# A layer of attention and feed-forward on eight cores: the row statistics of two token blocks, summed on VectorE instead of TensorE

**Profile.** One profiled execution on the slowest core, in us unless ns is written; L12 is line 12 of the kernel. 1 busy time (PEld: TensorE's weight loads), 2 busy tenths in 40 slices (PEclk: granted clock), 3 DMA queues, 4 the chain that ended last, 5 costly groups with the idle time before them and its releaser, 6 DMA issues.

```text
span 3432.5 us, 37954 instructions; the slowest of 8 cores (3416.8 to 3432.5 us)
## 1 busy us (share of the span) xinstructions
PE 3236.9 (94%) x16304; PEld 1564.2 (46%) x16304; DVE 562.1 (16%) x983; ACT 482.8 (14%) x703; POOL 124.5 (4%) x239
## 2 busy tenths in 40 slices
PE   5899999999889999999999999999999999888974
PEld 2357545854444444444444444444444444333431
DVE  2332000043620011000000000000000000111387
ACT  2222100123630000000000000000100000000155
POOL 0000000000000000000000000000000000000000
PEclk9999999999999999999999999999999999999997
DMA  9574463413673443344434455444643345998675
GB/s 157 84 119 69 78 115 70 75 25 126 230 160 68 77 77 74 74 76 81 77 74 98 99 104 104 98 98 100 130 78 74 74 78 105 197 193 193 212 274 208
DMA packets 69574, 386.45 MB, mean 113 GB/s; under 512 B 8096, under 2 KB 8352, under 8 KB 33952
## 3 DMA queue, kind: packets, MB, share of 16 engines
q0 software_dynamic: 33840, 243.35, 40.5%
q1 hardware_dynamic: 35568, 140.66, 11.9%
HBM read 560.21 MB, written 67.11 MB: 183 GB/s over the span
## 4 chain that ended last, share of the span: by engine, by line
PE 81%; DMA 7%; DVE 5%; ACT 3%; issue 3%; DVEq 1%; SPq 0%; ACTq 0%; POOLq 0%
PE psp L554 35%; PE psp L630 24%; PE psp L384 9%; PE psp L393 7%; DMA pb_d<-stb 3%; DMA stb<-pa_d 2%; PE psp L503 2%; PE psp L482 2%; DVE xc L695 1%; DVEq L891 1%; DVE xs L803 1%; ACT ob L1016 1%; PE psp L405 1%; ACT sq L948 1%; DMA bet<-bet_d 1%
## 5 line engine op out<-in xcount | busy, mean ns | idle before, releaser
L554 PE MATMUL psp<-hid,wf 128*128 128x512 bf16 x5120 | 1110.2, 380 | 7.0 <-DMA wf<-Wf 5.8
L630 PE MATMUL psp<-wf,hb 128*128 128x512 bf16 x3456 | 755.1, 381 | 33.8 <-DVE stb L856 32.1
L554 PEld LDWEIGHTS psp<-hid,wf 128*128 128x128 bf16 x5120 | 501.7, 98 | 613.5 <-issue 12.8
L630 PEld LDWEIGHTS psp<-wf,hb 128*128 128x128 bf16 x3456 | 339.0, 98 | 448.6 <-issue 46.3
L847 DVE TENSOR_TENSOR hb<-rl 128x512 bf16<-128x512 bf16 x128 | 54.5, 425 | 1494.9 <-ACT rl L1043 1494.9
L384 PE MATMUL psp<-xc,w 128*128 128x512 bf16 x1024 | 234.2, 391 | 16.1 <-DVE xc L695 16.1
L630 PE MATMUL psp<-wf,moe 128*128 128x512 bf16 x1024 | 222.3, 379 | 1.6 <-DVE hb L847 1.6
L1043 ACT ACTIVATE rl<-psp 128x512 bf16<-128x512 f32 x128 | 76.5, 598 | 918.2 <-PE psp L554 918.2
L676 PE MATMUL psp<-wc,hb 128*128 128x512 bf16 x640 | 149.4, 398 | 26.0 <-DVE pt L867 26.0
L384 PEld LDWEIGHTS psp<-xc,w 128*128 128x128 bf16 x1024 | 100.8, 100 | 149.1 <-issue 36.2
L630 PEld LDWEIGHTS psp<-wf,moe 128*128 128x128 bf16 x1024 | 100.1, 98 | 122.7 <-issue 2.1
(11 more groups left out here) (127 smaller groups left out, 1432.3 us busy)
## 6 DMA issues: line engine op xcount, KB each, us to landing
wf<-Wup POOLq DMA_DIRECT2D x64, 1024.0 KB, 8.5
wf<-Wf POOLq DMA_DIRECT2D x32, 1024.0 KB, 8.6
wf<-WdA POOLq DMA_DIRECT2D x32, 1024.0 KB, 9.4
xc<-xb POOLq DMA_DIRECT2D x16, 1024.0 KB, 34.0
xs<-xn SPq DMA_DIRECT2D x8, 2048.0 KB, 9.3
y_d<-xs SPq DMA_DIRECT2D x8, 2048.0 KB, 7.0
pa_d<-sta SPq DMA_DIRECT2D x64, 256.0 KB, 8.4
stb<-pa_d SPq DMA_DIRECT2D x64, 256.0 KB, 7.4
```

The costliest lines, as they stand in the source:

```text
L554: mm = t.matmul(psp[:, f % 4], w[:, 128 * c:128 * c + 128], x[:, c] if nk == 32 else x[:, c, 512 * h:512 * h + 512], start=(c == 0), stop= ...
L630: mm = t.matmul(psp[:, tc], src[:, c, 128 * tc:128 * tc + 128], w[:, 512 * k:512 * k + 512], start=(is_start and k == 0), stop=(is_stop an ...
```

**Old kernel.**

- time, median of 3 runs: 3645.05 us
- lowest and highest of them: 3432.89 and 3661.69 us
- the profiled execution: 3434.09 us
- its span, slowest core: 3432.5 us
- spans of its eight cores: 3416.8 to 3432.5 us
- granted TensorE clock, by core: 0.976 to 0.981 of full speed
- busy: TensorE (PE) / VectorE (DVE) / ScalarE (ACT): 94% / 16% / 14%
- the first 440 us: DVE, centring of the four blocks (L695): 70.8 us busy

**Task.**

```python
def _layernorm(x, axis=-1, eps=1e-5):
    m = jnp.mean(x, axis=axis, keepdims=True)
    v = jnp.var(x, axis=axis, keepdims=True)
    return (x - m) / jnp.sqrt(v + eps)

x = x + _layernorm(attn(_layernorm(x)))   # attn: q, k, v of width 1024 from Wqkv, softmax(q k / 32) v, Wo
x = x + _layernorm(ffn(_layernorm(x)))    # ffn: relu(x up)**2 down + (top-2 gate sum) * x fc1 expert fc2, layernorm
```

**Patch.** For the two own blocks alone, VectorE sums x over its 32 chunks with two strided reductions (256 tokens each) into `m_rep`, and adds the 32 chunks of squares one by one into `t_rep`. One fp32 matmul with a ones matrix for each of the two then sums over the partitions. On VectorE this work is placed among the last K evictions (block 0) and behind them (block 1). ScalarE makes the squares of block 0 ahead of its V evictions and those of block 1 between its V evictions of j = 2. TensorE makes the two matmuls of block 0 behind step j = 0 of V and those of block 1 in the middle of step j = 3. Some small tiles move to make room for the fp32 ones matrix, which is one more load of 64 KB.

```diff
@@ -411,6 +413,12 @@
                     t.matmul(psp[:, 1], onb[:], sq[e % 2][:, 1], start=False,
                              stop=(e == 15)).then_inc(sq_use, 1)
 
+        def own_stats(bi):
+            t.wait_ge(st_var, bi)
+            t.wait_ge(own_sum, bi - 1)
+            t.matmul(psp[:, 0], onf[:], m_rep[:], start=True, stop=True)
+            t.matmul(psp[:, 1], onf[:], t_rep[:], start=True, stop=True).then_inc(own_mm, 1)
+
         def r_columns(blocks, n_rdy):
             t.wait_ge(r_rdy, n_rdy)
             for k, b in enumerate(blocks):
@@ -432,7 +440,7 @@
             kq_group(o_koth(dc, 2), w1[dc % 5], xc[2])
             kq_group(o_koth(dc, 3), w1[dc % 5], xc[3])
         r_columns((2, 3), 2)
-        stats(2, 0)
+        t.wait_ge(s_onf, 16)
         for j in range(4):
             n0, n1 = 8 + 2 * j, 9 + 2 * j
             t.wait_ge(w1_ld[n0 % 5], 16 * (n0 // 5 + 1))
@@ -440,8 +448,10 @@
             for b in (2, 3):
                 for tc in range(4):
                     v_group(o_voth(j, b, tc), w1[n0 % 5], w1[n1 % 5], xc[b], tc)
-            if j == 1:
-                stats(3, 1)
+                if j == 0 and b == 3:
+                    own_stats(2)
+                if j == 3 and b == 2:
+                    own_stats(3)
         for dc in range(8):
             s = (1, 2, 3, 0)[dc % 4]
             loads1 = 4 if s == 0 else 3
@@ -700,6 +710,42 @@
             v.wait_ge(qkv_mm, o + 1)
             v.tensor_mul(dst, psp[:, 4 + o % 4], r_rep[b][:]).then_inc(kq_ev, 1)
 
+        def own_sums(b, u):
+            v.wait_ge(x_ld[b], 64)
+            v.wait_ge(r_rdy, 2 + b)
+            f = slice(256 * u, 256 * u + 256)
+            v.reduce_sum(m_rep[:, f], xc[b][:, :, f].rearrange("p c t -> p t c"), axis=AX.X)
+
+        def own_squares(b, ks):
+            for k in ks:
+                v.wait_ge(sq_rdy, 32 + 16 * b + k + 1)
+                if k == 0:
+                    ins = v.tensor_add(t_rep[:], sq[0][:, 0], sq[0][:, 1])
+                else:
+                    v.drain()
+                    v.tensor_add(t_rep[:], t_rep[:], sq[k % 2][:, 0])
+                    v.drain()
+                    ins = v.tensor_add(t_rep[:], t_rep[:], sq[k % 2][:, 1])
+                if k < 15:
+                    ins.then_inc(sq_add, 1)
+                else:
+                    ins.then_inc(own_sum, 1)
+
+        def own_finish(b):
+            bi = 2 + b
+            v.wait_ge(own_mm, b + 1)
+            v.tensor_scalar_mul(m_rep[:], psp[:, 0], 1.0 / H)
+            v.drain()
+            v.tensor_mul(t_rep[:], m_rep[:], m_rep[:])
+            v.drain()
+            v.scalar_tensor_tensor(t_rep[:], psp[:, 1], 1.0 / H, t_rep[:],
+                                   ALU.mult, ALU.subtract).then_inc(st_var, 1)
+            for p in range(8):
+                x = xc[b][:, 4 * p:4 * p + 4]
+                v.tensor_sub(x, x, m_rep[:].unsqueeze(1).broadcast_to([128, 4, 512])).then_inc(xc_rdy, 1)
+            v.wait_ge(st_sd, bi + 1)
+            v.reciprocal(r_rep[b][:], t_rep[:]).then_inc(r_rdy, 1)
+
         stats(0, 2)
         v.wait_ge(r_rdy, 1)
         for dc in range(4):
@@ -710,11 +756,23 @@
             kq_evict(o_koth(dc, 3), Ko[:, dc, 512:1024], 3)
         for dc in range(4, 8):
             kq_evict(o_koth(dc, 2), Ko[:, dc, 0:512], 2)
+            if dc == 6:
+                own_sums(0, 1)
+            if dc == 7:
+                own_squares(0, range(4, 8))
             kq_evict(o_koth(dc, 3), Ko[:, dc, 512:1024], 3)
+            if dc == 5:
+                own_sums(0, 0)
+            if dc == 6:
+                own_squares(0, range(0, 4))
         v.wait_ge(rc_mm, 1)
         v.tensor_copy(rcol[:, 0:8], psp[:, 2, 0:8]).then_inc(rc_cp, 1)
-        stats(2, 0)
-        stats(3, 1)
+        own_squares(0, range(8, 16))
+        own_finish(0)
+        own_sums(1, 0)
+        own_sums(1, 1)
+        own_squares(1, range(16))
+        own_finish(1)
         v.wait_ge(r_rdy, 4)
         for dc in range(8):
             for b in range(2):
@@ -957,14 +1015,34 @@
         s.wait_ge(s_cst, 64)
         stats(0, 2)
         stats(1, 3)
-        stats(2, 0)
+        def own_square(b, k):
+            if k == 0:
+                s.wait_ge(x_ld[b], 64)
+                if b == 0:
+                    s.wait_ge(sq_use, 32)
+                else:
+                    s.wait_ge(own_sum, 1)
+            elif k >= 2:
+                s.wait_ge(sq_add, 15 * b + k - 1)
+            s.activation(sq[k % 2][:], xc[b][:, 2 * k:2 * k + 2], AF.Square).then_inc(sq_rdy, 1)
+
+        def own_sd(b):
+            s.wait_ge(st_var, 3 + b)
+            s.activation(t_rep[:], t_rep[:], AF.Sqrt, bias=epsc).then_inc(st_sd, 1)
+
+        for k in range(16):
+            own_square(0, k)
         s.wait_ge(rc_cp, 1)
         for j in range(4):
             for b in (2, 3):
                 for tc in range(4):
                     v_evict(o_voth(j, b, tc), Vo[:, 4 * (b - 2) + tc, 256 * j:256 * j + 256], 4 * (b - 2) + tc)
-            if j == 1:
-                stats(3, 1)
+                    if j == 1 and b == 2 and tc == 0:
+                        own_sd(0)
+                    if j == 2:
+                        own_square(1, 8 * (b - 2) + 2 * tc)
+                        own_square(1, 8 * (b - 2) + 2 * tc + 1)
+        own_sd(1)
         for dc in range(8):
             for b in range(2):
                 n = 2 * dc + b
```

More of the change, by code:

```diff
@@ L117, in build_program @@
     ident_f = din("ident_f", [128, 128])
+    ones_f = din("ones_f", [128, 128])
     out_d = nc.dram_tensor("out", [8, 128, H], F32, kind="ExternalOutput")
@@ L201, in build_program @@
     scol = small("scol", [128, 8])
[L202 to L205, removed]
+    sv1 = at("sv1", [128, 8, 8], F32, 117 * KB)
+    sv2 = at("sv2", [128, 8, 4], F32, 117 * KB + 256)
+    zs1 = at("zs1", [128, 8, 2], F32, 117 * KB + 384)
+    zs2 = at("zs2", [128, 8, 2], F32, 117 * KB + 448)
+    onf = small("onf", [128, 128])
     c2 = at("c2", [128, 8, 16], F32, 116 * KB)
@@ L246, in build_program @@
     o_st = [sem(f"o_st{s}") for s in range(3)]
-    dv = sem("dv")
+    s_onf, sq_add, own_sum, own_mm = (sem(n) for n in ("s_onf", "sq_add", "own_sum", "own_mm"))
     def tokens(tc):
@@ L1083, in sp @@
         y.dma_start(cs[:], cst[:]).then_inc(s_cst, 16)
+        y.dma_start(onf[:], ones_f[:]).then_inc(s_onf, 16)
         y.wait_ge(t_mm, 16)
@@ L1220, in make_inputs @@
         "ident_f": np.eye(128, dtype=np.float32),
+        "ones_f": np.ones((128, 128), np.float32),
     }
```

**Effect.** The edit hardly moved the run time (-0.46%).

The changed kernel takes 0.9954 of the time before, with a 95% interval of 0.9934 to 0.9974: about 16 us less, where 34 us less was forecast. Its lowest run took 3416.9 us and its profiled execution 3419.5 us, against 3430.8 us for the lowest run before. In some executions of either kernel the cores of one die run at a lower clock and everything takes several per cent longer (this is why the first median before was 3645.05 us); the ratio leaves those out.

What follows compares the result with a forecast made beforehand. TensorE was taken to bound the stretch where the change acts; -40.2 us of statistics + 4 of fp32 matmuls + 2.5 of waiting gave about -34 us, from 3434 to 3400 us, range 3382 to 3428.

Steps and rivals of the forecast that it cites:

- The sign: Whole kernel: faster, about 34 us less, 1.0%; chances 0.03 faster by over 2%, 0.94 within 2%, 0.03 slower by over 2%.
- the term of 40.2 us: TensorE's statistics of the two own blocks, 20.1 us each, 64 matmuls and the wait for ScalarE's squares, leave the path.
- The term for its waits: TensorE in the V groups at the first own block: a wait of 2 to 3 us, entered in the sum as 2.5 us.
- a strided reduction of 8,192 elements a partition: VectorE's sums over chunks: 9.2 us each from 2.29 us for a tile of 2,048, 37 us in all.
- the centring: VectorE, 8 x 2.29 us: claimed still to end before the Q groups need it.
- Evictions that keep up: VectorE's reductions (37 us) and additions (51 us) stay off TensorE's path if evictions keep up, with three other banks in hand.
- a stall through evictions: Strongest opposite case: reductions of 37 us each stall TensorE some 45 us at each block, kernel about 3490 us; no own chance.
- The wait of the fifth V group: First own block: all 16 squares precede ScalarE's first V eviction, the last eight wait for VectorE; TensorE waits 2 to 3 us.
- The second block, forecast as just enough: Second own block's squares, two per V group, need 3.2 us of VectorE against 3.5 us of TensorE.
- The additions of 512 columns: VectorE's 64 additions of squares: 0.69 us each, with drains perhaps 0.8 us, 51 us in all.
- a fp32 matmul: TensorE's four new matmuls for the statistics: no row prices one, 1 us each allowed, 4 us in all.

**Why the prediction was wrong.**

It forecast 34 us less, and a time of 3400 us; measured were about 16 us less (ratio 0.9954, interval 0.9934 to 0.9974). The sign was right, and so was the term of 40.2 us that leaves TensorE. The term for its waits was mis-sized: 2.5 us in the forecast, 22.3 us measured with all that came of them.

**Main cause.** The change takes 40.2 us of statistics off TensorE and gives back only 3.4 us in fp32 matmuls. But each of VectorE's four strided reductions takes 14.16 us, and what comes behind them is late: VectorE's additions and with them ScalarE's squares, and the K and V evictions that stand behind them in the queues of VectorE and ScalarE. TensorE waits 16.9 us in the V groups (2.80, 7.23 and 6.88 us), loses 0.5 us where its last matmuls drain ahead of the waits, and runs 4.9 us slower than its usual pace behind the two long ones: 22.3 us given back. With the same 8,192 elements read next to one another a reduction took 8.68 us, all three waits were gone, and the stretch from the last K group to the first Q group was 22.3 us shorter.

**The step that failed: a strided reduction of 8,192 elements a partition was put at 9.2 us, four times the 2.29 us of a tile of 2,048; it took 14.16 us.** The row it scaled was the centring, which reads along the tokens, one next to the other. The reduction reads 32 elements that lie 1,024 bytes apart for each output: 1.73 ns an element (9.37 us for 5,376 of them, 14.16 us for 8,192), against 1.06 ns without the stride. The Trainium skill, page "Advanced Engine Details and Errata", section "SBUF Cachelines", says that SBUF has lines of 16 bytes and that a read which goes to another line each time pays a penalty. The traces agree in kind: 0.67 ns more an element with 1,024 bytes between reads. No run here took another distance, so that lines of 16 bytes are the reason is not shown.

**Evictions that keep up.** The forecast held VectorE's work to be off the path if evictions kept up, and gave the slack as three banks, for reductions of 9.2 us. It named a stall through evictions only for reductions four times slower, 37 us each, some 45 us at each block. With the reductions cut to 21 of 32 chunks, 9.37 us each, TensorE waited 0.63 us, the stretch was 35.8 us shorter than before, and the kernel's lower times were 3392 to 3395 us. At the forecast's price the schedule thus gave the forecast's time; 4.8 us more in each reduction used up its slack.

**The wait of the fifth V group, forecast at 2 to 3 us.** It was 7.23 us, since ScalarE makes all 16 squares of the first own block ahead of its first V eviction. The forecast had the last eight of them wait for VectorE; already the third stood 40 us for VectorE's first addition. The last square began 24.7 us into the stretch, against 15.1 us with reductions of 9.37 us. With part of the squares moved behind V evictions, and the last K eviction ahead of the additions, this wait and the one of 2.80 us were gone although the reductions still took 14.16 us. At this block length and order are both needed for the loss; the forecast saw the order and mis-sized the length.

**The second block, forecast as just enough.** The forecast set 3.2 us of VectorE for two squares against 3.5 us of TensorE for a V group. The pace was right: two squares and their additions took 3.1 us. They began late: ScalarE reached the third square at 280.6 us and stood 16.79 us, until the reductions had ended and the first addition was made, and TensorE waited 6.88 us for the evictions behind it. With reductions of 9.37 us ScalarE stood 7.22 us at the same place, and TensorE did not wait.

**The clock, not in the forecast.** TensorE's granted clock was 1.00 through the statistics of the kernel before, in which it had waits of at most 0.9 us between short runs of matmuls. A row of its timeline there, and one of its windows (the stretch and its length; then busy us and count of PE, PEld, DVE, ACT and POOL; then PEclk, the share of the full clock granted; DMA share and GB/s):

```profile
209.07 0.38 PE L410 MATMUL psp<-sq,onb 128*128 128x512 bf16 x1 [0.87 <-ACT sq L948]
...
210.00:220.00 10.00, 7.55 (x32) 2.86 (x33) 0.00 (x0) 7.81 (x9) 0.00 (x0) 1.00 1.04 169
```

In the long waits of the changed kernel it fell:

```profile
210.00:220.00 10.00, 7.10 (x64) 5.88 (x61) 9.00 (x15) 5.92 (x6) 0.00 (x0) 1.00 1.00 167
220.00:230.00 10.00, 2.87 (x14) 2.04 (x15) 7.67 (x12) 6.11 (x9) 0.00 (x0) 0.74 0.78 134
230.00:240.00 10.00, 10.00 (x87) 8.59 (x86) 0.00 (x0) 0.95 (x2) 0.00 (x0) 0.92 0.01 2
...
290.00:300.00 10.00, 4.04 (x37) 3.36 (x35) 9.37 (x5) 1.71 (x2) 0.00 (x0) 0.82 0.00 1
300.00:310.00 10.00, 9.09 (x58) 7.13 (x59) 8.93 (x14) 8.13 (x11) 0.00 (x0) 0.67 0.00 1
```

Slices of one microsecond show when:

```profile
223.00:224.00 1.00, 0.00 (x0) 0.00 (x0) 0.85 (x2) 0.52 (x1) 0.00 (x0) 1.00 0.94 147
225.00:226.00 1.00, 0.00 (x0) 0.00 (x0) 0.91 (x2) 0.51 (x2) 0.00 (x0) 0.50 0.99 164
...
232.00:233.00 1.00, 1.00 (x12) 0.89 (x10) 0.00 (x0) 0.00 (x0) 0.00 (x0) 1.00 0.00 0
```

TensorE stood from 219.9 us on; the clock was 0.50, 1.2 GHz in place of 2.4 GHz, from 225 to 231 us, that is at the end of the wait and for the first four microseconds of matmuls behind it. Behind the second long wait it was 0.50 until 306 us. So the matmuls there take 16.28 us in place of 14.1 and 23.91 us in place of 21.1, and a wait of about 7 us cost 9 to 10 us. On two other cores (4 and 5) the clock fell around the wait of 2.8 us as well, and the 32 matmuls took 4.92 and 5.32 us in place of 3.65. With the wait cut to 0.63 us nothing was lost behind it.

**What held.** The additions of 512 columns cost 0.692 us and follow one another 0.77 us apart (0.8 forecast), a fp32 matmul 0.86 us (1 allowed), the centring ended in time for the Q groups, and what TensorE gained in the stretch came through to the end: 14.3 us there, about 16 us by the ratio.

**What to carry to other kernels.**

Price an operation that reads across a tile by a row with the same stride, or measure it alone; one with the same element count is not enough. When work moves to an idle engine, ask what else stands in its queue, and in that of each engine that waits for it: the lateness of an eviction that the bottleneck does not feel is the number of banks less one, times the length of a group. Here that is 3 x 3.5 = 10.5 us: the V eviction due at 283.7 us came at 300.3 us, and TensorE began to wait at 294.0 us. Put evictions ahead of side work in every queue, and count a wait of some microseconds of the matmul engine dearer than its length, since the clock can go with it.

**What the runs showed of the hardware.**

VectorE's reduction of bf16 from SBUF took 1.73 ns an element with 1,024 bytes between reads and 1.06 ns with none between. The Trainium skill, page "VectorE: DVE Perf Modes", section "The perf-mode tier table", lists this operation as one that knows no faster mode than one element a cycle. For bf16 the trace agrees: the 1.06 ns are about the 1.12 ns an element (2.29 us for 2,048) of the centring; no run here tries other types. An fp32 matmul of 512 columns with its 128 x 128 weights took 0.86 us, four times the 0.22 us between bf16 matmuls of the same shape.
